# Value path of the local-attention layers: projected values, rearranged by DMA and weighed per head, in place of mixed x rows

## The edit

Each turn now projects the values of the tile two ahead with the 128x1024 value weights (`project_v`) into PSUM banks 0 and 1, which so serve three projections a turn. ScalarE copies them to `vrow`. Ten DMAs of SBUF to SBUF (`move_values`) bring them into windows of 64 rows, twice over the halves of the heads. `weigh` multiplies, for each head and window, 64 rows of values by the attention weights, 64 matmuls with 64x64 weights and 32 moving columns, into the turned outputs of all heads. The outputs are copied by ScalarE and VectorE, 512 columns each, and projected with `wo` in 4 matmuls a turn (8 before). `mix`, `value_rows`, `head_weights` and their copies are gone. On ScalarE `place_v` stands before the exponentials, and `place_p` before the square of the next q. The core of the diff, its indentation cut by 16; of the functions that go only the first line is kept, they stand whole above:

```diff
-xw = lb("xw", [P, 2, 4, P])
-yb = lb("yb", [P, 2, LH, 2 * P])
+vrow = lb("vrow", [P, 2, INNER])
+vw = lb("vw", [P, 2, 4, CH])
+ot = lb("ot", [P, 2, LH // 2, 2 * P])
...
+v_in = [sem(f"l{call}_v_in{x}") for x in range(2)]
+MOVES = 10
+def moved(L, t):
+    return v_in[t % 2], L * (TILES // 2 * MOVES * 16) + (t // 2 + 1) * MOVES * 16
...
+            def move_values(t):
+                if not 0 <= t < tiles:
+                    return
+                if t >= 2:
+                    sp.wait_ge(*done("o_ready", t - 1))
+                for e in range(2):
+                    cols = slice(e * CH, (e + 1) * CH)
+                    sp.dma_start(vw[64 * e:64 * e + WIN, t % 2, 0, :], vrow[P - WIN:P, (t + 1) % 2, cols]).then_inc(v_in[t % 2], 16)
+                sp.wait_ge(*done("v_placed", t + 1))
+                for e in range(2):
+                    cols = slice(e * CH, (e + 1) * CH)
+                    sp.dma_start(vw[64 * e + WIN:64 * e + 64, t % 2, 0, :], vrow[0:WIN, t % 2, cols]).then_inc(v_in[t % 2], 16)
+                    for w in range(1, 4):
+                        sp.dma_start(vw[64 * e:64 * e + 64, t % 2, w, :], vrow[32 * w - 32:32 * w + 32, t % 2, cols]).then_inc(v_in[t % 2], 16)
...
+            for i in turns:
+                next_weights(i)
+                move_values(i + 2)
+            if not final and turns is not BEFORE:
...
                 if t >= TILES and t % 4 == 0 and a == 0:
                     pe.wait_ge(*done("out_done", (t - TILES) // 4 + 1))
-                pe.wait_ge(*(done("q_read", t + 1) if a else done("k_read", t)))
+                if a:
+                    pe.wait_ge(*done("q_read", t + 1))
+                elif t >= 2:
+                    pe.wait_ge(*done("v_placed", t - 1))
+                else:
+                    pe.wait_ge(*done("k_read", t))
...
+            def project_v(t):
+                if not 0 <= t < tiles:
+                    return
+                if t % TILES == 0:
+                    pe.wait_ge(IN["wv_in"], 16 * (L + first + t // TILES + 1))
+                if t + 1 < tiles:
+                    pe.wait_ge(*done("k_read", t + 2))
+                else:
+                    pe.wait_ge(*done("v_placed", t))
+                u, o = t % TILES // QT, WIN + t % QT * P
+                for x in range(2):
+                    last = nc.tensor.matmul(ps[:, x, :], xa[:, u, o:o + P], wv[:, x * CH:(x + 1) * CH], start=True, stop=True)
+                last.then_inc(N["v_ready"], 1)
...
-                if t >= 2:
-                    pe.wait_ge(*done("xw_done", t - 1))
-                elif t == 1:
+                if t >= 3:
+                    pe.wait_ge(*done("p_placed", t - 2))
+                elif t:
                     pe.wait_ge(*done("k_placed", t))
-                if t % TILES in (4, 5) and t - 3 >= 0:
-                    pe.wait_ge(*done("mh_read", 4 * (t // TILES) + 2 * (t % TILES - 3)))
...
-            def value_rows(t):
...
-            def mix(t, half):
...
-            def project(i, part):
...
+            def weigh_may_start(t):
+                if not 0 <= t < tiles:
+                    return
+                pe.wait_ge(*moved(L, t))
+                pe.wait_ge(*done("p_placed", t + 1))
+                if t + 1 < tiles:
+                    pe.wait_ge(*done("s_read", t + 2))
+                else:
+                    pe.wait_ge(*done("o_read_a", t))
+                    pe.wait_ge(*done("o_read_v", t))
+            def weigh(t):
+                if not 0 <= t < tiles:
+                    return
+                if not 0 <= t - 2 < tiles:
+                    weigh_may_start(t)
+                for k in range(4):
+                    for w in range(4):
+                        for x in range(4):
+                            e, g = x % 2, 2 * k + x // 2
+                            c = e if x < 2 else 1 - e
+                            last = nc.tensor.matmul(ps[64 * c:64 * c + 64, 4 + e, k * P + 32 * w:k * P + 32 * w + 32],
+                                                    vw[64 * e:64 * e + 64, t % 2, w, g * LD:(g + 1) * LD],
+                                                    ptl[64 * e:64 * e + 64, g, 32 * w:32 * w + 32],
+                                                    start=k == 0 and w == 0, stop=True, skip_group_check=True)
+                last.then_inc(N["o_ready"], 1)
+            def project(i):
                 n, half = divmod(i - 2, 2)
                 if not 0 <= n < tiles // 2:
                     return
-                if part == 0:
-                    pe.wait_ge(*done("mh_read", 4 * (n // 8) + 2 * half + 2))
-                    if half == 0:
-                        pe.wait_ge(*done("y_read_v", 4 * n + 4))
-                        pe.wait_ge(*done("y_read_a", 4 * n + 4))
-                        pe.wait_ge(*done("g_read", n))
-                for h in range(8 * half + 4 * part, 8 * half + 4 * part + 4):
-                    last = nc.tensor.matmul(ps[:, 6, 0:2 * P], mh[:, h, :], yb[:, n % 2, h, :], start=h == 0, stop=h == LH - 1,
+                if half == 0:
+                    if n % 8 == 0:
+                        pe.wait_ge(IN["wo_in"], 16 * (L + first + n // 8 + 1))
+                    pe.wait_ge(*done("o_read_v", 2 * n + 2))
+                    pe.wait_ge(*done("o_read_a", 2 * n + 2))
+                    pe.wait_ge(*done("g_read", n))
+                for g in range(4 * half, 4 * half + 4):
+                    if g % 4 == 3:
+                        weigh_may_start(i)
+                    last = nc.tensor.matmul(ps[:, 6, 0:2 * P], wo[:, g, :], ot[:, n % 2, g, :], start=g == 0, stop=g == LH // 2 - 1,
                                             skip_group_check=True)
...
-            def head_weights(g, e, bank):
...
             for i in turns:
-                mix(i - 1, 1)
                 project_qk(i + 3, 1)
                 ln_mean(i)
                 ln_spread(i)
-                head_weights_at(i, 0, 0)
                 transpose_q(i + 2)
                 score(i + 1)
                 transpose_k(i + 2)
+                project_v(i + 2)
                 gate(i)
-                head_weights_at(i, 1, 0)
+                transpose_p(i)
                 project_qk(i + 4, 0)
-                transpose_p(i)
-                project(i, 0)
+                project(i)
                 ln_variance(i)
-                head_weights_at(i, 0, 1)
-                head_weights_at(i, 1, 1)
-                project(i, 1)
-                mix(i, 0)
-                value_rows(i + 1)
+                weigh(i)
                 other(i)
                 output(i)
...
-                act.wait_ge(*done("y_ready", 2 * t))
+                act.wait_ge(*done("o_ready", t))
                 nc.scalar.activation(ptl[:, :, :].rearrange("p (x g) n -> p x (g n)", x=2), ps[:, 2:4, :], ACT.Copy).then_inc(N["p_placed"], 1)
-            def place_value_rows(t):
...
+            def place_v(t):
+                if not 0 <= t < tiles:
+                    return
+                act.wait_ge(*done("v_ready", t + 1))
+                if t:
+                    act.wait_ge(*moved(L, t - 1))
+                nc.scalar.activation(vrow[:, t % 2, :].rearrange("p (x n) -> p x n", x=2), ps[:, 0:2, :], ACT.Copy).then_inc(N["v_placed"], 1)
...
             for i in turns:
-                take_mixed(i - 1, 1)
+                take_weighed(i - 1)
                 place_mask(i + 1)
                 square_qk(i + 3, 1)
                 place_q(i + 2)
-                take_head_weights(i, 0, 0)
                 ln_square(i)
                 place_k(i + 2)
-                take_head_weights(i, 1, 0)
+                place_v(i + 2)
                 exponentials(i + 1)
+                place_p(i)
                 square_qk(i + 4, 0)
-                place_p(i)
                 deviations(i + 3)
                 ln_deviation(i)
                 gelu(i)
-                take_head_weights(i, 0, 1)
-                take_head_weights(i, 1, 1)
-                take_mixed(i, 0)
-                place_value_rows(i + 1)
...
-            def take_mixed(t, half):
...
+            def take_weighed(t):
+                if not 0 <= t < tiles:
+                    return
+                dve.wait_ge(*done("o_ready", t + 1))
                 if t >= 4:
                     dve.wait_ge(*done("g_ready", t // 2 - 1))
-                o = t % 2 * P + half * 64
-                for w in range(2):
-                    ins = nc.vector.tensor_copy(
-                        yb[:, t // 2 % 2, :, o + 32 * w:o + 32 * w + 32].rearrange("p (g e) n -> p e g n", e=2)[:, 1],
-                        ps[:, 5, w * 256:(w + 1) * 256].rearrange("p (g n) -> p g n", n=WIN))
-                ins.then_inc(N["y_read_v"], 1)
+                o = t % 2 * P
+                nc.vector.tensor_copy(ot[:, t // 2 % 2, 4:8, o:o + P], ps[:, 5, :].rearrange("p (g n) -> p g n", n=P)).then_inc(N["o_read_v"], 1)
...
             for i in turns:
-                take_mixed(i - 1, 1)
```

(130 more changed lines are left out.)

10 lines of the change are left out of this document (4 added, 6 removed).

## The computation

```python
qkv = x @ Wqkv                          # x: (2, 1024, 128), Wqkv: (128, 3 * 1024)
q, k, v = jnp.split(qkv, 3, -1)         # each split into 16 heads of 64
q, k = l2norm(q) * qs, l2norm(k) * ksc  # then both turned by the rotary tables
# each window of 32 query rows sees its own 32 rows and the 32 rows before them
sim = jnp.einsum('bhwie,bhwje->bhwij', q, look(k)) * 8.0
attn = jax.nn.softmax(jnp.where(mask, -big, sim), -1)
out = jnp.einsum('bhwij,bhwje->bhwie', attn, look(v))
x = x + out @ Wo                        # Wo: (1024, 128)
x = x + ffn(layernorm(x))               # hidden width 341, gelu gate
```

## Where the time went without the edit

| What | Value |
| --- | --- |
| time, median of 3 runs | 5012.71 us (4991.13 to 5028.16) |
| span of the profiled execution, first to last instruction | 5008.5 us |
| busy in the whole span | PE 92%, DVE 75%, ACT 69%, POOL 44% |
| one stretch of 1400 us within the second set of layers (3400 to 4800 us) | PE busy 1346.45 us, DVE 1167.96 us, ACT 1134.67 us, POOL 859.37 us; granted TensorE clock 1.00 |
| turns in that stretch (runs of the exponentials, one a turn) | 80, so 17.5 us a turn |
| DMA in that stretch | share 0.04 of the engines, 11 GB/s |

### Profiler output for the unedited kernel

The page is one execution under the profiler, slowest core; times in us unless marked ns, Lnnn a source line. Parts: engine busy times, 40 slices in busy tenths (PEclk is TensorE's granted clock), DMA queues, the critical chain, the costliest instruction groups (busy, mean ns, idle before and its releaser), DMA issues. The chain is left out here.

```text
span 5008.5 us, 125957 instructions
## 1 busy us (share of the span) xinstructions
PE 4584.8 (92%) x51324; PEld 2718.1 (54%) x51324; DVE 3760.3 (75%) x5802; ACT 3480.4 (69%) x5475; POOL 2201.4 (44%) x1271
## 2 busy tenths in 40 slices
PE   6999999969999999999999599789999999999997
PEld 2433444336666666666666234356666666666664
DVE  4877777357888888888887287278888888888884
ACT  1766666537878888887887146378888787888884
POOL 1111010036656565665655010066566565656551
PEclk6999999779999999999999679689999999999998
DMA  4221120000000000000000130000000000000000
GB/s 80 42 42 34 28 41 3 2 32 10 10 7 19 2 24 2 15 10 16 10 6 2 37 52 3 32 10 10 2 15 10 15 10 15 10 2 24 2 6 9
DMA packets 70047, 87.97 MB, mean 18 GB/s; under 512 B 22532, under 2 KB 44288, under 8 KB 68864
## 3 DMA queue, kind: packets, MB, share of 16 engines
q1 hardware_dynamic: 67720, 76.41, 6.6%
q10 hardware_dynamic: 1728, 3.15, 0.4%
HBM read 65.11 MB, written 13.63 MB: 16 GB/s over the span
## 5 line engine op out<-in xcount | busy, mean ns | idle before, releaser
L1097 PE MATMUL ps<-l_wqk,l_xa 128*128 128x512 f32 x1536 | 773.2, 627 | 42.4 <-DVE l_rs L1563 42.0
L691 DVE TENSOR_REDUCE a_pm<-ps 128x1 f32<-128x512 f32 (+3 forms) x912 | 566.7, 658 | 207.0 <-PE ps L585 203.4
L1207 PE MATMUL ps<-l_yb,l_mh 128*128 128x256 f32 x3072 | 710.2, 381 | 2.1 <-issue 2.1
L789 ACT ACTIVATE a_pt<-ps 128x512 f32<-128x512 f32 x864 | 482.5, 600 | 322.0 <-PE ps L591 316.5
L1520 POOL TENSOR_TENSOR l_pn<-l_pe,l_rl 128x1024 f32<-128x1024 f32 x192 | 365.2, 1902 | 558.2 <-DVE l_rl L1601 558.1
L1207 PEld LDWEIGHTS ps<-l_yb,l_mh 128*128 128x128 f32 x3072 | 564.3, 190 | 74.6 <-issue 5.5
L1563 DVE TENSOR_TENSOR l_rs<-ps,l_tab 128x512 f32<-128x512 f32 x768 | 491.0, 681 | 0.0
L1097 PEld LDWEIGHTS ps<-l_wqk,l_xa 128*128 128x128 f32 x1536 | 276.7, 194 | 378.3 <-issue 297.1
L1511 POOL TENSOR_TENSOR l_qkn<-l_rc,l_rn 128x1024 f32<-128x1024 f32 x192 | 386.4, 2013 | 202.9 <-DVE l_rn L1581 202.9
L1503 POOL TENSOR_TENSOR l_rc<-l_rc,l_rs 128x1024 f32<-128x1024 f32 x192 | 451.9, 2354 | 44.6 <-DVE l_rs L1563 44.6
L1571 DVE TENSOR_REDUCE l_ss<-l_sq 128x16 f32<-128x1024 f32 x384 | 464.8, 1211 | 2.8
(11 more groups left out here) (225 smaller groups left out, 9134.9 us busy)
## 6 DMA issues: line engine op xcount, KB each, us to landing
l_wqk<-in_lWqkv SPq DMA_DIRECT2D x24, 512.0 KB, 4.4
scratch<-a_parts SPq DMA_DIRECT2D x12, 768.0 KB, 4.8
a_qs<-scratch SPq DMA_DIRECT2D x72, 128.0 KB
a_ks<-scratch SPq DMA_DIRECT2D x60, 128.0 KB
l_wvt<-in_lWvT SPq DMA_DIRECT2D x12, 512.0 KB, 5.2
l_wo<-in_lWo SPq DMA_DIRECT2D x12, 512.0 KB, 6.7
l_w<-in_lW SPq DMA_DIRECT2D x12, 341.0 KB, 2.9
scratch<-b_parts SPq DMA_DIRECT2D x4, 768.0 KB, 4.9
```

The source lines that it names most:

```text
L691: nc.vector.tensor_reduce(to, src, AX.X, ALU.max).then_inc(s1_free, 1)
L789: nc.scalar.activation(pt[:, K % 3, n - GROUPS[k][0], :], ps[:, 3 + N2 % 3, :], ACT.Exp).then_inc(s2_free, 1)
L1097: last = nc.tensor.matmul(ps[:, x, :], xa[:, u, o:o + P], wqk[:, a * INNER + x * CH:a * INNER + (x + 1) * CH], start=True, stop=True)
L1207: last = nc.tensor.matmul(ps[:, 6, 0:2 * P], mh[:, h, :], yb[:, n % 2, h, :], start=h == 0, stop=h == LH - 1, skip_group_check=True)
```

## Forecast, written ahead of the run

The layers were taken as bound by TensorE's work; it saves 0.7 us a turn (134 us), of which 0.45 us (about 85 us) arrives, giving 4930 us, 8 times in 10 between 4830 and 5110 us.

## Measured

Change in run time: +5.2%.

The kernel with the change takes 5265.52 us (median of 4 runs, 5251.49 to 5274.73), the kernel before 5015.02 us (4 runs, 4991.13 to 5028.16): a ratio of 1.0517, 95% interval 1.0485 to 1.0549. The 250 us are 1.30 us in each of the 192 turns.

The account below looks back on a forecast made before the run.

Parts of the forecast that it names:

- TensorE's sum: TensorE's work in a layer turn: loses about 4.5 us, gains 1.8 us value projection and 2.0 us small matmuls, net -0.7 us.
- the chain: Serial order in each turn, from banks 0 and 1 serving three projections: rotate k through rotate q; turns expected near 17.0 us.
- the wait in the chain: VectorE, with some 13.7 us of work a turn, waits about 3 us in the serial chain, giving turns near 17.0 us.
- the 134 us: TensorE's expected saving over all layer turns, at 0.7 us a turn; about 85 us was expected to arrive.
- The way to the other side: Strongest risk: moves take some 11 us, so the loop weigh to weigh sets the turn at 18.2 us, giving 5145 us.
- some latency: Unsized addition to the 4.5 us for a turn's 1 MB of moves, expected to fit a window of about 9 us.

## Review

### Why the prediction was wrong

The forecast was 4930 us, faster by 1.7%. The kernel took 5265.52 us, 5.2% slower and above the stated range of 4830 to 5110 us.

**The main cause.** The value projection and its copy were put into the serial chain that sets a turn. The projection shares PSUM banks 0 and 1 with q and k, so it starts only when VectorE has rotated k. Its copy stands on ScalarE before the exponentials, and the next q waits for that copy. From k's rotation to q's square one turn took 3.47 us before and 6.36 us after, 1.0 us of it the copy of p, which moved there from the next link. With the value projection in banks 2 and 3 at the end of the turn, its copy last in ScalarE's list, four value buffers for two and all work kept, the kernel took 4959.84 us, 305.7 us less, and 0.9912 of the kernel before. The loss was the place of the work, not the work.

**TensorE's sum held in direction.** It forecast 0.7 us a turn less work, with 1.8 us for the value projection and 2.0 us for the small matmuls, which took 1.98 and 2.07 us. With the chain freed, TensorE was busy 16.47 us a turn, 0.42 us less than before. In the kernel as changed it was busy 16.98 us: the granted clock was 0.97 on average where it was 1.00 before, and a projection of k that took 1.88 us a turn earlier took 2.89 us soon after an idle time of 1.67 us, with a granted clock of 0.63 from 4164 to 4168 us. The loss does not need the lower clock: with only the copy of v moved behind the exponentials the clock in the layers was 1.00 and the time 5286.74 us (one run).

**The step that failed** is the wait in the chain: "VectorE has some 13.7 us of work and waits about 3 us in that chain, so I expect turns near 17.0 us". The chain was named rightly (rotate k, project v, copy it, exponentials, copy p, square q, rotate q), but it was closed over VectorE's work and not added up link by link. No row stands behind the 3 us. VectorE was idle 2.91 us a turn before the change already (17.56 less 14.65 us), so the value projection and its copy got almost no price. VectorE worked 14.03 us a turn and waited 4.90 us, and the turn took 18.93 us. The chain also does not end with the rotation of q. On ScalarE, with no gap from 4154.44 us, in the turn followed come the copy of v, a table load, the exponentials, copy p, q's square, a second table load, the square roots and, as in all turns with FFN work, a third load and the gelu, until 4163.2 us: 8.8 us in a row. TensorE needs that gelu for the other half of the FFN, which stands before the next projection of k in its list. So a link added before the exponentials comes out at the end of the turn. A sum of the rows before, with 2.0 us of value projection and 1.0 us of copy put in front of the table load in place of the 2.5 us in which VectorE took the maxima, and the load of 1.28 us then no longer hidden, would have shown some 1.8 us more in such a turn.

**TensorE's share of busy time misled.** At 96% busy it looked like the limit, and the forecast took 85 of the 134 us that it expected TensorE to save as the kernel's gain. But in the turn followed before the change the links of the chain close as well, 16.52 us with gaps of less than 0.1 us between them: TensorE was full and the chain was full too. The Trainium skill's page "Perfetto Trace Analysis" says, under "Identifying the Most-Contended Engine", that one should optimise first the engine with the highest occupancy, though for TensorE it holds matmul busy time to be a poor measure and judges by the weight loads' share among others; these were busy 899.07 of the 1400 us before. By occupancy alone a change that takes work from TensorE should have helped; here the kernel became slower, since three engines waited on one chain. The page's next section, "Optimization Strategy", says to look at the gaps between that engine's instructions and at what releases them; with that the trace agrees, with the 1.7 us in which TensorE waits for the gelu.

**The way to the other side was the wrong one.** The forecast feared the moves, at 5145 us if they took 11 us. Without any move the kernel took 5225.39 us (one run) with the same turn of 18.93 us, so they did not set the turn; the copy of v waited 1.4 us in all for them in 79 turns. Their packets came to 4.1 us of 16 engines' time a turn, from the 201 MB and the queue's shares of the two spans (21.2% and 6.6%), where 4.5 us were forecast; issuing the ten took SyncE 6.4 us in the turn followed, for which the forecast had only "some latency". The risk was elsewhere.

**A smaller cause.** Mixed rows came in two halves before; now one copy of the outputs on VectorE comes late in its list, and the mask on ScalarE and with it the square of k wait for it. With ScalarE copying all outputs the kernel took 5176.06 us, so this is worth some 90 us, net of ScalarE's longer copy. How much of it is left once the chain is freed wasn't tried; with the value projection at the end of the turn the mask still waited 117.7 us in 80 turns for VectorE's copy, half as long as before that move.

### What to carry to other kernels

When a software pipeline gets a new stage, add up one turn link by link from the starts in the timelines, over all engines and until the chain closes, before counting busy time. Look for two things: which buffer the new stage borrows, and so whom it waits for and who waits for it, and what stands behind it in the lists of the in-order engines. If the added work can go where an engine waits anyway, put it there: here the same instructions cost 250 us in one place, and in another left the kernel 0.9% under its old time.

### What was not expected of the hardware

The 64 small matmuls, with 64x64 weights and 32 moving columns, took 2.07 us; the score, 64 matmuls with 64x32 weights and 64 moving columns, 1.48 us before the change. Half the columns and twice the weights cost more here, not less.

Moves of 201 MB between places in SBUF, at 67 GB/s in the layers, left the VectorE instructions of the rotation as they were: its half of 512 columns took 681 ns both before and after.

A table load took 1.28 us, and the exponentials began 0.01 us after it. In the turns followed it cost nothing before the change, when ScalarE waited 0.20 us more for its operand behind it, and its full time after, when the copy ahead of it was what ScalarE had waited for. The Trainium skill's page "ScalarE: Activation LUTs", under "What ACT_TABLE_LOAD costs", gives 1283 ns for the load, with which the rows agree, and about 1380 ns of draining besides, which does not show in these rows.
